# Batch 0's first eight heads of each context attention prepared inside the stage in front

## The diff under test

The query and key projections of batch 0, their copies, their parts, the clearing of the stacked tile and the stacking and turning of heads 0 to 7 are issued inside the stage in front (self-attention for L0x and L3x, mamba for L1x, shared-KV attention for L2x), into buffers that live for the whole kernel. The context stage keeps batch 0's values, the transfers of heads 8 to 15, which read the parts kept there, and everything of batches 1 to 3. The stacked tiles are now four halves, the kept one and three of the stage's own. The parts of batch 0 are made by GpSimd, not VectorE, and all transfers are in SyncE's queue. The expert stage lays some of its small tiles over the kept buffers, which makes room. Cut below are renamings and the same insertions in mamba (at step 58 of TensorE, the parts on GpSimd after its last scan input).

The new helpers:

```diff
+def ahead_project(k, pe, name, bank, which):
+    if which == "q":
+        pe.matmul(k.ps[:, bank, :], w(k, name, "wq"), k.xTs[:, 0, :], start=True, stop=True).then_inc(k.pre["q_proj"], 1)
+    else:
+        pe.matmul(k.ps[:, bank, 0:CTX], w(k, name, "wk"), k.ctxTs[:, 0, :], start=True, stop=True).then_inc(k.pre["k_proj"], 1)
+
+
+def ahead_keep(k, act, name, bank, which, out):
+    c, biased = CROSS.index(name) + 1, name != "L3x"
+    act.wait_ge(k.pre[which + "_proj"], c)
+    at = k.ps[:, bank, 0:CTX] if which == "k" else k.ps[:, bank, :]
+    if which == "q" and name == "L0x":
+
+        at, out = at.rearrange("p (hi lo) -> p lo hi", lo=16), out.rearrange("p (lo hi) -> p lo hi", lo=16)
+    act.activation(out, at, ACT.Identity, bias=w(k, name, "b" + which) if biased else 0.0).then_inc(k.pre[which + "_sb"], 1)
+
+
+def ahead_clear(k, pool, name):
+    c = CROSS.index(name) + 1
+    pool.memset(k.pre_q[64:P].rearrange("p h t -> p (h t)").bitcast(F32), 0.0).then_inc(k.pre["cleared"], 1)
+    pool.memset(k.pre_k[64:P].rearrange("p h t -> p (h t)").bitcast(F32), TWO_ONES).then_inc(k.pre["cleared"], 1)
+    pool.wait_ge(k.pre["cleared"], 2 * c)
+
+
+def ahead_parts(k, pool, chain, name, qf, kf):
+    c = CROSS.index(name) + 1
+    pool.wait_ge(k.pre["q_sb"], c)
+    split_parts(pool, chain, qf, k.pre_qp, True, True, k.pre["q_parts"])
+    pool.wait_ge(k.pre["q_parts"], c)
+    pool.wait_ge(k.pre["k_sb"], c)
+    split_parts(pool, chain, kf, k.pre_kp, True, True, k.pre["k_parts"])
+    pool.wait_ge(k.pre["k_parts"], c)
+
+
+def ahead_stack(k, sp, name):
+    c = CROSS.index(name) + 1
+    sp.wait_ge(k.pre["q_parts"], c)
+    for n in range(PARTS):
+        sp.dma_start(k.pre_q[DH * n:DH * (n + 1), :, :], k.pre_qp[0:64, n, :]).then_inc(k.pre["q_stacked"], 16)
+    sp.wait_ge(k.pre["k_parts"], c)
+    for n in range(PARTS):
+        sp.dma_start(k.pre_k[DH * n:DH * (n + 1), :, :], k.pre_kp[0:64, n, :]).then_inc(k.pre["k_stacked"], 16)
+
+
+def ahead_turn(k, sp, name):
+    c, N = CROSS.index(name) + 1, PARTS * DH
+    sp.wait_ge(k.pre["cleared"], 2 * c)
+    sp.wait_ge(k.pre["q_stacked"], 16 * PARTS * c)
+    for to, at, rows_ in ((N, DH, 2 * DH), (N + 2 * DH, 0, DH), (2 * N, 2 * DH, DH), (2 * N + DH, 0, 2 * DH)):
+        sp.dma_start(k.pre_q[to:to + rows_, :, :], k.pre_q[at:at + rows_, :, :]).then_inc(k.pre["turned"], 16)
+    sp.wait_ge(k.pre["k_stacked"], 16 * PARTS * c)
+    for to in (N, 2 * N):
+        sp.dma_start(k.pre_k[to:to + N, :, :], k.pre_k[0:N, :, :]).then_inc(k.pre["turned"], 16)
+
```

```diff
+                def project_ahead(which):
+                    if which == "q":
+                        pe.wait_ge(s["xT_sb"], 1)
+                        if rotated:
+                            pe.wait_ge(k.loaded[following], 16)
+                            pe.wait_ge(k.ctx_in, 16 * BATCH)
+                    if reader[A_BANK]:
+                        pe.wait_ge(*reader[A_BANK])
+                    reader[A_BANK] = (k.pre[which + "_sb"], CROSS.index(following) + 1)
+                    ahead_project(k, pe, following, A_BANK, which)
...
+                    if J == AHEAD_AT:
+                        project_ahead("q")
+                    if J == AHEAD_AT + 2:
+                        project_ahead("k")
...
                                 copy_k(batch_at(J, K_AT + 1))
+                            if J == AHEAD_AT + 1:
+                                act.wait_ge(s["q_parts"], BATCH - 1)
+                                ahead_keep(k, act, following, A_BANK, "q", qf[:, :])
+                            if J == AHEAD_AT + 3:
+                                act.wait_ge(s["k_parts"], BATCH - 1)
...
+                    if J == AHEAD_AT:
+                        ahead_clear(k, pool, following)
+                    if J == AHEAD_AT + 3:
+                        ahead_parts(k, pool, chain, following, qf[:, :], kf[:, 0:CTX])
...
+                        ahead_stack(k, sp, following)
+                    if J == AHEAD_AT + 11:
+                        ahead_turn(k, sp, following)
                     if half_at(J, STACK_AT) is not None:
```

```diff
+    AHEAD_READY = (k.pre["turned"], AHEAD_TURNED * (CROSS.index(name) + 1))
+
+    def half_ready(n):
+        return AHEAD_READY if n == 0 else (s[f"turned_{n % 4}"], (TURNED + 16) * (n // 4) + (TURNED if n % 4 else 0))
...
-        qs = sb("qs", [P, 2, H, SEQ], BF16)
-        ks = sb("ks", [P, 2, H, CTX], BF16)
+        more_q = sb("qs", [P, 3, HH, SEQ], BF16)
+        more_k = sb("ks", [P, 3, HH, CTX], BF16)
+        q_half = [k.pre_q] + [more_q[:, n] for n in range(3)]
+        k_half = [k.pre_k] + [more_k[:, n] for n in range(3)]
...
-                        pe.wait_ge(s[f"turned_{n % 4}"], TURNED + (TURNED + 16) * (n // 4))
+                        pe.wait_ge(*half_ready(n))
...
-                    if batch_at(J, Q_AT) is not None:
+                    if batch_at(J, Q_AT):
                         project_q(batch_at(J, Q_AT))
-                    if batch_at(J, K_AT) is not None:
+                    if batch_at(J, K_AT):
                         project_k(batch_at(J, K_AT))
...
-                def first_k_rows():
-                    N = PARTS * DH
-                    act.wait_ge(s["first_parts"], 2)
-                    for c in range(PARTS):
-                        act.dma_start(ks[DH * c:DH * (c + 1), 0, 0:HH, :], kp[0:64, 0, c, :]).then_inc(s["first_k"], 16)
-                    act.wait_ge(s["k_cleared"], 1)
-                    act.wait_ge(s["first_k"], 16 * PARTS)
-                    for to in (N, 2 * N):
-                        act.dma_start(ks[to:to + N, 0, 0:HH, :], ks[0:N, 0, 0:HH, :]).then_inc(s["turned_0"], 16)
-
...
-                    if half_at(J, Q_AT + 4) == 0:
-                        first_k_rows()
...
-                for n in range(4):
-                    if n == 1:
-                        pool.wait_ge(s["first_parts"], 2)
-                    buf, heads = n // 2, slice(HH * (n % 2), HH * (n % 2) + HH)
-                    pool.memset(qs[64:P, buf, heads].rearrange("p h t -> p (h t)").bitcast(F32), 0.0).then_inc(s["q_cleared"], 1)
-                    if n < 2:
-                        pool.memset(ks[64:P, n].rearrange("p h t -> p (h t)").bitcast(F32), TWO_ONES).then_inc(s["k_cleared"], 1)
-                pool.wait_ge(s["k_cleared"], 2)
-                pool.wait_ge(s["q_cleared"], 4)
+                for n in range(1, 4):
+                    pool.memset(q_half[n][64:P].rearrange("p h t -> p (h t)").bitcast(F32), 0.0).then_inc(s["q_cleared"], 1)
+                    pool.memset(k_half[n][64:P].rearrange("p h t -> p (h t)").bitcast(F32), TWO_ONES).then_inc(s["k_cleared"], 1)
+                pool.wait_ge(s["k_cleared"], 3)
+                pool.wait_ge(s["q_cleared"], 3)
...
-                    if batch_at(J, Q_AT + 1) == 0:
-                        dve.wait_ge(s["q_sb"], 1)
-                        split_parts(dve, chain, qf[:, :], qp[:, 0], True, True, s["first_parts"])
-                    if batch_at(J, K_AT + 1) == 0:
-                        dve.wait_ge(s["k_sb"], 1)
-                        split_parts(dve, chain, kf[:, :], kp[:, 0], True, True, s["first_parts"])
+                    if batch_at(J, PAD_AT) == 0:
                         pad_v()
...
                 def stack_q(n):
-                    b, (buf, heads) = n // 2, heads_of(n)
-                    sp.wait_ge(*((s["first_parts"], 1) if b == 0 else (s["q_parts"], b)))
-                    if n == 1:
-
-                        sp.wait_ge(s["turned_0"], TURNED)
+                    b = n // 2
+                    if b:
+                        sp.wait_ge(s["q_parts"], b)
+                    else:
+
+                        sp.wait_ge(*half_ready(0))
...
                     for c in range(PARTS):
-                        sp.dma_start(qs[DH * c:DH * (c + 1), buf, heads, :], qp[parts_of(n), buf, c, :]
+                        sp.dma_start(q_half[n % 4][DH * c:DH * (c + 1), :, :], qp[b % 2][parts_of(n), c, :]
...
-                    if half_at(J, Q_AT + 3) is not None:
+                    if half_at(J, Q_AT + 3):
                         stack_q(half_at(J, Q_AT + 3))
...
-                    if half_at(J, Q_AT + 5) is not None:
+                    if half_at(J, Q_AT + 5):
```

The shared-KV stage, the shared tiles of the expert stage, and the kept buffers:

```diff
+                    if step == AHEAD_AT:
+                        project_ahead("q")
+                    if step == AHEAD_AT + 1:
+                        project_ahead("k")
...
+                    if step == ALL:
+                        pool.wait_ge(s["added"], 2 * ALL)
+                        ahead_clear(k, pool, following)
+                        ahead_parts(k, pool, chain, following, qf[:, :], kf[:, :])
...
+                    if step == AHEAD_AT:
+                        ahead_keep(k, act, following, M_BANK, "q", qf[:, :])
+                    if step == AHEAD_AT + 1:
+                        ahead_keep(k, act, following, M_BANK, "k", kf[:, :])
```

(121 more changed lines are left out.)

31 lines of the change are left out of this document (13 added, 18 removed).

## The program it belongs to

```python
def context_attention(x, ctx, mask, Wq, bq, Wk, bk, Wv, bv, Wo, bo):   # layers 1, 2 and 3
    q, k, v = heads(x @ Wq.T + bq), heads(ctx @ Wk.T + bk), heads(ctx @ Wv.T + bv)
    s = jnp.einsum('bhqd,bhkd->bhqk', q, k) / jnp.sqrt(8)
    s = jnp.where(mask == 0, -1e9, s)          # layer 1; layer 3 masks the other way, layer 2 not
    z = jnp.einsum('bhqk,bhkd->bhqd', softmax(s), v)
    return merge(z) @ Wo.T + bo                # layer 3 has no biases; layer 0 no scale and no Wo
...
x = layernorm(x + L0_attn(x));    x = layernorm(x + L0_xattn(ctx, x));             x = layernorm(x + L0_ffn(x))
x = layernorm(x + L1_mamba(x));   x = layernorm(x + L1_xattn(x, ctx, ctx, mask1)); x = layernorm(x + L1_experts(x))
x = layernorm(x + L2_sharedkv(x)); x = layernorm(x + L2_xattn(x, ctx, ctx));       x = layernorm(x + L2_ffn(x))
x = layernorm(x + L3_attn(x));    x = layernorm(x + L3_xattn(x, ctx, ctx, mask3)); x = layernorm(x + L3_ffn(x))
```

## The kernel as it stood

| | us |
|---|---|
| measured, median of 3 | 3181.26 |
| the profiled execution, its time and its span | 3180.67, 3179.0 |
| TensorE, VectorE, ScalarE, GpSimd busy | 2673.7, 2051.8, 1338.2, 973.9 |
| L0x: first clearing on GpSimd, first scores, first turned scores | 292.7, 310.4, 324.8 |
| L1x: the same | 1004.9, 1022.6, 1039.3 |
| L2x: the same | 2137.9, 2155.6, 2170.1 |
| L3x: the same | 2722.6, 2739.8, 2754.7 |

### One profiled run, no edit

The page is one execution under the profiler, slowest core; times in us unless marked ns, Lnnn a source line. Parts: engine busy times, 40 slices in busy tenths (PEclk is TensorE's granted clock), DMA queues, the critical chain, the costliest instruction groups (busy, mean ns, idle before and its releaser), DMA issues. The chain is left out here.

```text
span 3179.0 us, 43632 instructions
## 1 busy us (share of the span) xinstructions
PE 2673.7 (84%) x15373; PEld 1238.2 (39%) x15420; DVE 2051.8 (65%) x5405; ACT 1338.2 (42%) x2298; POOL 973.9 (31%) x1214
## 2 busy tenths in 40 slices
PE   6996869987875988898988999977864999698998
PEld 1332424433322442354563444443432232344555
DVE  6884761159997655666784666656576887573444
ACT  2664643266552551221213433425641567363221
POOL 3202100058895101333433555543044110200000
PEclk9998879988887999999999999988875999798999
DMA  5310410000001500122230000003100220330000
GB/s 119 68 32 16 96 29 1 0 1 0 1 0 34 121 14 6 41 51 55 51 71 19 1 1 1 1 3 62 19 1 15 49 45 17 73 74 1 4 4 7
DMA packets 52134, 95.66 MB, mean 30 GB/s; under 512 B 14966, under 2 KB 36266, under 8 KB 46462
## 3 DMA queue, kind: packets, MB, share of 16 engines
q1 hardware_dynamic: 49468, 89.68, 13.5%
q10 hardware_dynamic: 2448, 3.18, 0.5%
HBM read 46.20 MB, written 1.38 MB: 15 GB/s over the span
## 5 line engine op out<-in xcount | busy, mean ns | idle before, releaser
L1860 POOL TENSOR_TENSOR mamba_dbu<-mamba_du,mamba_b 128x512 f32<-128x512 f32 x128 | 245.6, 1919 | 41.3 <-DVE stream L1890 12.5
L1890 DVE TENSOR_TENSOR_SCAN stream<-mamba_da,mamba_dbu 128x512 f32<-128x512 f32 x128 | 217.1, 1697 | 15.9 <-issue 10.7
L1620 PE MATMUL ps<-stream,weights 128*128 128x512 f32 x256 | 155.9, 718 | 61.8 <-DVE stream L1900 45.1
L2724 DVE CUSTOM_DVE_ANT_0 ps<-ps,bconst 128x512 f32<-128x512 f32 (+3 forms) x256 | 119.3, 511 | 115.9 <-PE ps L2566 115.9
L577 DVE TENSOR_REDUCE L3a_negmax<-ps 128x1 f32<-128x512 f32 x256 | 162.4, 683 | 40.3 <-PE ps L306 29.0
L577 DVE TENSOR_REDUCE L0a_negmax<-ps 128x1 f32<-128x512 f32 x256 | 162.4, 683 | 38.7 <-PE ps L306 35.7
L408 ACT ACTIVATE L0a_probs<-ps 128x512 f32<-128x512 f32 x256 | 143.6, 599 | 71.4 <-PE ps L325 69.8
L408 ACT ACTIVATE L3a_probs<-ps 128x512 f32<-128x512 f32 x256 | 143.7, 600 | 69.2 <-PE ps L325 67.6
L165 POOL TENSOR_SCALAR vareps<-mv 128x4 f32<-128x4 f32 x24 | 8.8, 369 | 509.3 <-DVE mv L1356 509.0
L2787 ACT ACTIVATE skv_probs<-ps 128x1024 f32<-128x1024 f32 (+3 forms) x128 | 90.1, 704 | 176.7 <-PE ps L2591 176.7
L190 PE MATMUL ps<-stream,xT 128*64 128x512 f32 x512 | 130.0, 625 | 15.0 <-DVE moa_v L2347 7.2
(11 more groups left out here) (621 smaller groups left out, 6486.2 us busy)
## 6 DMA issues: line engine op xcount, KB each, us to landing
moa_masks<-picked SPq DMA_DIRECT2D x32, 512.0 KB
stream<-stream SPq DMA_DIRECT2D x28, 192.0 KB
stream<-gate_up_down_in SPq DMA_DIRECT2D x16, 272.0 KB, 3.7
stream<-value_output_in SPq DMA_DIRECT2D x16, 256.0 KB, 3.5
moa_gateb<-gates SPq DMA_DIRECT2D x32, 128.0 KB
stream<-ffn_in SPq DMA_DIRECT2D x16, 180.5 KB, 3.3
L0a_qs<-L0a_qs SPq DMA_DIRECT2D x16, 128.0 KB
L0x_qs<-L0x_qs SPq DMA_DIRECT2D x16, 128.0 KB
```

What stands on the lines that cost most here:

```text
L1620: pe.matmul(ps[:, SUM_BANK + j, :], k.ident, hc[:, (J * i + j) % RING, :], start=n == 0, stop=n == N - 1).then_inc(s["summed"], 1)
L1860: pool.tensor_tensor(dbu[:, m % RING, :], du[:, b % 2, j, :], bsb[:, i % B_RING, :], ALU.mult).then_inc(s["dbu_ready"], 1)
L1890: dve.tensor_tensor_scan(out=hs[:, m % RING, :], data0=da[:, m % RING, :], data1=dbu[:, m % RING, :], initial=0.0, op0=ALU.mult, op1=ALU.a ...
L2724: last = dve.tensor_tensor_reduce(ps[:, bank + a, 0:n], ps[:, bank + a, 0:n], later[:, SEQ - n:], -1.0, 3e38, ALU.add, ALU.min, negmax[:, ...
```

## Timing with the edit

Run time went down by 1.4%.

The kernel after the change took 3137.01 us (median of 4 runs, 3134.67 to 3138.19), before 3181.69 us in the same comparison: ratio 0.9855, 95% interval 0.9843 to 0.9867, 44.7 us faster. The profiled execution has a span of 3136.5 us, 42.5 us less than before.

A forecast was written before the change was run, and what follows sets the result against it. Latency was taken to bound the kernel where the change acts, not any engine's rate. 14 us per unmasked and 11 per masked stage, together 50, against 6 for moved work, gave 3137 us, range 3122 to 3156.

The forecast's parts named there:

- The main cause: Start of each context attention: a serial chain leaves TensorE without scores; in the first, scores start at 310.42, stage at 292.74.
- What stands ahead of the first scores: Context stage start: clearing of v, values and batch 1's query projection remain; scores about 4.6 us in, not 17.7.
- The second half of the heads: Context stage: its transfers go out at once, take 12 us, end about when the first half's scores do; hold goes.
- 14 us for each unmasked stage: Unmasked context stages: 14 us gained in each, from scores 13 us sooner and the second half's hold gone.
- 11 us for each masked stage: Masked context stages: 11 us gained in each, as VectorE does the mask (0.85 us), awaiting its transfer, before clearing v.
- 6 us for the moved work in the stages in front: Stages in front: projections and copies moved there cost 1 to 2 us for each stage, 6 us in all.
- The late transfers for L2x: End of shared-KV stage: transfers behind GpSimd's clearing and splitting end close to the next stage's start; it may gain less.
- The other side: Stages in front: inserted waits hold in-order queues over 13 us each, about 3195 us; slower by over 0.2% given 0.02.

## Looking back

### Why the prediction came out, and where two of its terms missed

The time was forecast at 3137 us, range 3122 to 3156, and measured at 3137.01. The main cause is the one that was named: the serial chain that prepares batch 0's first eight heads stood at the start of each context stage, and TensorE had no scores to make until it ended. With the chain made in the stage in front, the four context stages became 43.9 us shorter in the trace, of 42.5 us in the span. But that the forecast hit within 1 us is partly luck, because two errors of about 6 us cancel.

- **What stands ahead of the first scores.** The prediction said that the clearing of v, the values and batch 1's query projection remain, by the order of TensorE's queue, about 4.6 us. In the unmasked L0x it was 4.93 us (17.68 before). This step held.
- **The second half of the heads.** It was to be released about when the first half's scores end, so that its hold goes too. Its scores start 14.9 us into L0x, 29.7 before, and no wait of the scores for a transfer is left in the program. Held.
- **14 us for each unmasked stage.** Measured 13.7 and 14.1. Held.
- **11 us for each masked stage.** This term was mis-sized: measured 7.5 and 8.6, 16.1 us in place of 22. The prediction saw that VectorE comes to the mask before v, but took only 3 us off for it. VectorE stood until 4.8 us into L1x for the mask's transfer, and its mask operation took 1.93 us in place of the 0.85 that was reckoned. First scores came at 11.54 us in L1x and 9.24 in L3x, against 4.93 in L0x. The row that it was read from, the mask operation of the kernel before, does not show this order: there VectorE cleared v first and came to the mask behind it, without a wait.

```profile
1011.63 1.76 DVE L1134 MEMSET L1x_v<- 128x2048 f32 x1 [0.38 <-issue]
...
1013.66 0.85 DVE L1158 TENSOR_SCALAR L1x_mask_q<-L1x_raw_q 128x616 bf16<-128x616 int32 x1
```

The change itself moved the clearing of v from step -11 of the stage's schedule to step -9, behind the mask's step -10, so this cost is of its own making. With the mask put behind the clearing of v and the values, and nothing else changed, first scores came at 4.93 us in L1x too, the two stages became 5.0 and 4.8 us shorter, and the kernel took 3127.18 us. So the mask in VectorE's order explains 9.8 of the 11.7 us by which the masked stages gained less than the unmasked ones.

- **6 us for the moved work in the stages in front.** This term was mis-sized the other way: the stretches in front are 2249.8 us before and 2250.3 after, and 2249.7 with the moved work left out altogether (less 3.55 us for a clearing that this run had added at its start). The prediction charged durations of operations to stages in which the engines that do them wait for others: at the end of the shared-KV stage GpSimd went from 14.06 us idle to 4.13, and the stretch that ends with this stage went from 963.1 to 963.6 us. The sums of the stretches spread by up to 3.7 us over the kernels measured, so a price below some 4 us is not excluded.
- **The late transfers for L2x.** They were feared to end close to the next stage's start. They were issued until 2115.31, 1.55 us before L2x began at 2116.86. The second half's transfers, which wait for them, went out at 2117.33, 0.5 us late; the scores, 4.9 us into the stage, did not wait.

How much each part of the chain is worth: with only the transfers put back into the context stage, and projection, copies and parts left in front, the kernel took 3159.34 us. So the transfers are worth 22 of the 45 us. The rest is put down to the engine work that stood ahead of them, by subtraction and not by a run of its own. The start of L0x agrees: the first transfers went out 5.2 us into the stage before and at its start in this run, and the first scores came at 17.7 and 11.6 us. Eight waits of the scores for transfers, 36.1 us before, are gone after the change and are 30.5 us with the transfers back.

The other side, that inserted waits hold the queues of the stages in front by over 13 us each, did not come: the largest change of a stretch in front was 1.4 us. The sum behind it was also off: 13 us in each of four stages are 52 us, which takes back the 50 us of gain and no more, about 3183 us in place of the 3195 that was named.

### What to carry to other kernels

A stage that opens with a serial chain of small operations and transfers can have the chain made in the stage in front, wherever its inputs are final early; its price there is not the sum of its durations but what its engines and queues lack in slack, which here was too little to be told from none (below some 4 us). Count the gain by the first instruction that the chain releases and by what then stands ahead of it in each in-order queue: here the mask on VectorE, which the change had put in front of work that did not need it, took back 10 us. When a step moves out of a queue, look at what the steps left behind now stand behind.

### What the runs showed of the hardware that was not expected

**A mask operation on VectorE was held by a clearing on GpSimd.** After the change both run side by side at the start of L1x:

```profile
995.49 1.80 POOL L1129 MEMSET L1x_qs<- 64x2048 f32 x1
995.69 1.93 DVE L1239 TENSOR_SCALAR L1x_mask_q<-L1x_raw_q 128x616 bf16<-128x616 int32 x1 [11.08 <-DMA L1x_raw_k<-mask_kq]
997.23 0.94 POOL L1130 MEMSET L1x_ks<- 64x616 f32 x1
```

```profile
1011.51 0.48 DVE L1239 TENSOR_SCALAR L1x_mask_q<-L1x_raw_q 128x616 bf16<-128x616 int32 x1
```

The same operation took 1.93 us at 995.69, when GpSimd's clearing from 995.49 to 997.29 lay beside it, and 0.48 us at 1011.51, when GpSimd was not clearing. 997.29 + 0.48 is 997.77, near the 997.62 at which it ended; the next clearing in turn took 0.94 us, not 0.61. In L3x the mask operation took 2.07 us from 2690.11, beside a clearing that ended at 2691.85. The 0.85 us in the kernel before (1013.66) also lay beside a clearing (1013.06 to 1014.18), so it was not the time of the operation alone. The Trainium skill, in "SBUF — State Buffer", section "Who interferes with whom", says that the two engines share a pair of ports, that one instruction holds it to its end, and that a one-source operation of VectorE can need it in its two-port modes; the durations agree. VectorE's clearing of v, which reads nothing, took 1.76 us in L0x beside GpSimd's clearing (294.32 and 293.83) and the same 1.76 us in L1x (998.00), where only the last 0.2 us of a clearing lay beside it.

**L1x lost 3 us again halfway through, to TensorE's clock.** Up to its seventh copy of z the stage ran 10.4 us ahead of the kernel before, counted from the stage's start (86.9 and 97.3 us), at the eighth 7.5 (103.0 and 110.5). Busy time by stretch (us; PE, PEld, DVE, ACT, POOL; then granted clock, DMA share, GB/s), after and before:

```profile
1068.00:1080.00 12.00, 9.39 (x70) 5.00 (x68) 8.89 (x52) 6.58 (x13) 7.10 (x10) 1.00 0.21 52
1080.50:1090.00 9.50, 9.33 (x38) 4.60 (x39) 4.21 (x30) 2.83 (x5) 0.03 (x1) 0.50 0.55 108
```

```profile
1092.00:1105.00 13.00, 9.80 (x76) 5.27 (x72) 9.48 (x53) 6.69 (x14) 7.55 (x11) 1.00 0.24 58
1105.00:1114.50 9.50, 9.43 (x57) 4.56 (x58) 5.59 (x39) 4.84 (x9) 0.00 (x0) 0.82 0.54 106
```

In both kernels TensorE ran at the full clock, 2.4 GHz, then waited 3.27 us for the normalized tokens, and then the granted clock fell. After the change it was 0.50, 1.2 GHz, for the whole 9.5 us behind the wait; before it was 0.82 on average over the same length. By an estimate from these rows, 0.32 less of the clock over 9.5 us is 3.0 us, the size of the loss. The wait in front does not decide it. Behind a wait of 3.28 us the clock over the next 9.5 us was 0.50 with the transfers put back, and 0.83 with the preparation left out, where L1x runs the same program but for the wait for its prepared heads; there L1x took 160.1 us, 2.3 less than after the change. With the mask put behind v it was 0.50, behind a wait of 3.17 us. Why the low stretch lasted longer in some kernels is open.
